# Four transformer-like blocks on eight cores: the gated networks' ends by halves, a folded scale, and idle products at the stage transitions

## The chip, the cores and the metric

The kernel runs on the 8 cores of one Trainium2 chip. Each core has two of the sixteen batch rows (512 tokens of 256 features) and works alone. The metric is the device time of the slowest core in microseconds.

## What is computed

Every stage ends in a residual addition and a normalisation over the 256 features:

```
x = layernorm(x + attention(x))            # softmax attention, 16 heads, causal
x = layernorm(x + ffn0(x))                 # gated network, 704 channels
x = layernorm(x + linear_attention(x))     # gated delta rule, 32 value heads, conv over 4 tokens
x = layernorm(x + ffn1(x))                 # gated network, 2048 channels, 4-bit weights

# ffn0
g = (x @ gate_w.T) * gate_s;  u = (x @ up_w.T) * up_s
out = ((silu(g) * u) @ down_w.T) * down_s  # down_s: one factor for each of the 256 output features
```

## The kernel before

There are four stages, each an `nc.Block` with one instruction stream for each engine: `softmax_attention`, `gated_ffn` "f0", `linear_attention`, `gated_ffn` "f1". At the end of a block every engine executes a DRAIN (it waits for its own instructions) and then meets the others at a barrier. Within a block the engines wait for each other by semaphores, and the order of the work on each engine is written out by hand.

Tokens lie as four tiles of 128 rows, X. A stage needs them transposed, and as a rounded part XH and a rest XL, so that products of numbers in a fast format give f32 accuracy: high with high, high with low and low with high, three products where there would be one. The class `Norm` does the end of a stage for a group u of tiles: `vector_stats` and `vector_var` (DVE, L56 to L69), `gpsimd_rstd` (POOL, L71), `vector_rows` (DVE, L76), `tensor` (TensorE turns the rows, L83), `scalar` (ACT copies the turned rows to XH, and in f0 to XT as well, L93) and `vector_low` (DVE subtracts to get XL, L100). In the softmax attention and the linear attention this runs in two groups of two tiles; in `gated_ffn` it runs once, over all four tiles.

`gated_ffn` loops over blocks of 128 channels (6 in f0, 16 in f1): gate and up products into PSUM banks 0 to 3, activation on ACT, product on DVE, and two blocks later (LAG) the down products into banks 4 to 7, one bank for each tile. `down_half` is signalled after two tiles and after four. DVE then multiplies the sums by `down_s` into `scaled` (f0) and adds them to X in a second instruction; in f1 one instruction does both, with a constant. Before the end POOL of f0 prepares the next stage's first weights (`ahead`).

`linear_attention` is software-pipelined over 16 pairs of heads, with `front`, `step(n)` and `drain`. In its front TensorE projects the first keys, the decay inputs, queries and values; `decays` turns them into decay rows (ACT, DVE); `sums` squares' sums, `rk_cast` spreads the keys' norms, `keys` makes the key products, from which DVE makes the `matrices` (semaphore `mp_done`). In the drain `y_turn_last(t)` turns the last head's rows of tile pair t, DVE gates them (`gated_last`), ACT and DVE split them, and `out_product_last(t)` multiplies them with the output weights. `add_out_last`, the norm and the turning back follow.

In the softmax attention POOL masks each pair of heads (`weigh`, L219), joins the packed 4-bit weights of the last stage, and takes the root for the norm.

## Time and profile before

| | |
|---|---|
| median of 3 runs | 768.07 us (767.8 to 777.31) |
| profiled execution | 768.51 us, span of its slowest core 766.8 us |
| spans of the eight cores | 762.5 to 766.8 us |
| mean granted TensorE clock of that core | 0.952 |
| PE, DVE, ACT, POOL busy | 679.9, 583.5, 437.5, 370.4 us (89%, 76%, 57%, 48%) |

The page cuts the span into 40 slices of 19.2 us; each digit is the busy share in tenths, and PEclk is the granted clock in tenths of full speed:

```profile
PE   5996868579899999999999999999999987849995
PEld 3663756458788888888888888888888877748885
DVE  1694355878898998989989899898998963556554
ACT  1352534256676676766767767677676656314541
POOL 2341524435357474564745647456474453326440
PEclk9998886789999999999999999999999999959998
```

The softmax attention takes slices 1 to 4 (to 77 us), f0 the next one and a half (to 117 us), the linear attention the long middle (to 689 us), f1 the rest. In a timeline row the first number is the start, the second the time that the row's instructions took together, and the bracket behind it the idle time of the engine before it and what ended that.

### The profile page before, as it was taken

To read this page: it belongs to the slowest core of one execution; us is meant where nothing else is said; L and a number is where in the kernel's file an instruction comes from. 1 tells how busy PE (TensorE), PEld (TensorE's weight loads), DVE (VectorE), ACT (ScalarE), POOL (GpSimd) and SP (SyncE) were. 2 spreads that over 40 slices of the span, in tenths; PEclk is the share of its full clock that TensorE was granted. 3 is DMA by queue.
4 is the path that set the end of the run, shared out by engine and by line. 5 is a ranking of instruction groups with operands and counts; after the bars stand their busy time and mean duration, and the time that the engine had idled before them with its cause. 6 is when DMAs were issued, how large, how long until landed. Compare 5 with 4: busy or idle time off the path is not lost. (4 is left out here: it accounts for less than half of the span.)

```text
span 766.8 us, 16041 instructions; the slowest of 8 cores (762.5 to 766.8 us)
## 1 busy us (share of the span) xinstructions
PE 679.9 (89%) x6185; PEld 586.9 (77%) x6185; DVE 583.5 (76%) x1097; ACT 437.5 (57%) x987; POOL 370.4 (48%) x365
## 2 busy tenths in 40 slices
PE   5996868579899999999999999999999987849995
PEld 3663756458788888888888888888888877748885
DVE  1694355878898998989989899898998963556554
ACT  1352534256676676766767767677676656314541
POOL 2341524435357474564745647456474453326440
PEclk9998886789999999999999999999999999959998
DMA  8700001403305135052350513505132006700000
GB/s 244 244 3 2 1 0 32 70 7 64 69 17 84 18 68 82 4 84 16 70 85 1 85 15 70 83 3 83 13 74 56 16 15 101 92 0 1 2 1 28
DMA packets 22987, 38.36 MB, mean 50 GB/s; under 512 B 4800, under 2 KB 11008, under 8 KB 22144
## 3 DMA queue, kind: packets, MB, share of 16 engines
q1 hardware_dynamic: 22912, 37.34, 26.3%
q8 instruction: 50, 0.82, 0.4%
q14 instruction: 25, 0.20, 0.1%
HBM read 36.74 MB, written 0.59 MB: 49 GB/s over the span
## 5 line engine op out<-in xcount | busy, mean ns | idle before, releaser
L1412 DVE SCALAR_TENSOR_TENSOR conv_out<-delta_banks,taps_head,conv_out 128x510 f32<-128x510 f32 (+2 forms) x192 | 139.4, 739 | 6.7 <-ACT conv_out L1216 4.7
L1529 DVE TENSOR_TENSOR y<-delta_banks,c_level 128x512 f16<-128x512 f32 x112 | 77.2, 689 | 27.6 <-PE delta_banks L1796 25.5
L1114 POOL TENSOR_TENSOR y_cols_low<-XT,y_cols_high 128x1024 fp32r<-128x1024 f32 x14 | 33.2, 2369 | 81.8 <-ACT y_cols_high L1240 81.8
L1439 DVE TENSOR_TENSOR delta_matrices<-delta_banks,decay 128x768 f32<-128x768 f32 x64 | 58.2, 952 | 16.5 <-PE delta_banks L1724 15.2
L1682 PE MATMUL delta_banks<-XT_high,w_kqv_high 128*128 128x512 f32 x128 | 56.9, 445 | 6.0 <-PEq L520 3.6
L1216 ACT ACTIVATE conv_out<-delta_banks,taps_head 128x512 f32<-128x512 f32 x64 | 43.9, 686 | 29.3 <-PE delta_banks L1682 29.3
L1312 ACT ACTIVATE x<-delta_banks 128x512 f16<-128x512 f32 x80 | 47.6, 596 | 21.1 <-PE delta_banks L1814 21.0
L1317 ACT ACTIVATE t<-delta_banks 128x512 f16<-128x512 f32 x80 | 48.1, 602 | 11.5 <-PE delta_banks L1814 11.5
L1813 PEld LDWEIGHTS delta_banks<-y,t 128*128 128x128 f16 x640 | 42.4, 99 | 15.9 <-issue 8.3
L1424 DVE TENSOR_TENSOR_SCAN decay<-decays_spread,decay_seeds 128x256 f32<-128x256 f32 x60 | 54.5, 909 | 0.0
L1813 PE MATMUL delta_banks<-y,t 128*128 128x64 f16 x640 | 49.7, 194 | 4.4 <-DVE y L1529 4.0
L1682 PE MATMUL delta_banks<-XT_high,w_kqv_low 128*128 128x512 f32 x128 | 52.3, 409 | 0.0
L1682 PE MATMUL delta_banks<-XT_low,w_kqv_high 128*128 128x512 f32 x128 | 52.2, 408 | 0.0
L1253 ACT ACTIVATE conv_out<-conv_out 128x512 f32<-128x512 f32 x64 | 41.2, 644 | 16.0 <-DVE conv_out L1412 16.0
L1814 PE MATMUL delta_banks<-t,y 128*128 128x64 f16 x640 | 49.2, 194 | 0.0
L1098 POOL TENSOR_TENSOR qk_squares<-conv_out 128x512 f32<-128x512 f32 x32 | 33.3, 1041 | 30.4 <-ACT conv_out L1253 30.4
L1155 POOL TENSOR_SCALAR_AFFINE_SELECT m<-delta_matrices 128x512 f16<-128x512 f32 x32 | 19.6, 637 | 56.9 <-DVE delta_matrices L1439 56.9
L1741 PE MATMUL delta_banks<-w_out_high,y_cols_high 128*128 128x256 f32 x128 | 38.6, 302 | 8.5 <-DVE y_cols_low L1496 4.4
L1833 PE MATMUL delta_banks<-w_solved,delta_matrices 128*128 128x128 f32 x256 | 36.5, 285 | 10.6 <-DVE w_solved L1551 10.6
L1106 POOL TENSOR_TENSOR qk_rnorm<-qk_norm,c_mhalf 128x4 f32<-128x4 f32 x32 | 33.6, 1051 | 20.2 <-ACT qk_norm L1257 20.2
L1833 PEld LDWEIGHTS delta_banks<-w_solved,delta_matrices 128*128 128x128 f32 x256 | 31.1, 191 | 14.0 <-DVE w_solved L1551 13.9
L1814 PEld LDWEIGHTS delta_banks<-t,y 128*128 128x128 f16 x640 | 41.6, 98 | 0.2
(249 smaller groups left out, 2213.3 us busy)
## 6 DMA issues: line engine op xcount, KB each, us to landing
w_kqv_head<-in_w_in SPq DMA_DIRECT2D x16, 512.0 KB, 11.0
decays_spread<-decay_scratch SPq DMA_DIRECT2D x15, 512.0 KB, 9.8
w_z_head<-in_w_in SPq DMA_DIRECT2D x16, 256.0 KB, 5.5
w_out_head<-in_w_out SPq DMA_DIRECT2D x16, 256.0 KB, 10.1
up_words<-in_pg SPq DMA_DIRECT2D x1, 1024.0 KB, 11.0
up_words<-in_pu SPq DMA_DIRECT2D x1, 1024.0 KB, 13.7
up_words<-in_pd SPq DMA_DIRECT2D x1, 1024.0 KB, 14.8
delta_matrices<-in_sg SPq DMA_DIRECT2D x8, 128.0 KB, 5.4
```

Source lines behind the costliest of these rows:

```text
L1216: a.activation(cv[:, ct, :], bank[:, PB[ct], :], ACT.Copy, scale=cw[:, m % 2, ct, 3:4]).then_inc(s["conv_scaled"], 1)
L1253: a.activation(cv[:, ct, :], cv[:, ct, :], ACT.Silu).then_inc(s["silu_done"], 1)
L1312: a.activation(halves(flat(X16), lv, 0), packed(bank[:, XB[0], :], lv), ACT.Copy).then_inc(s["x_kept"], 1)
L1317: a.activation(halves(flat(T16), lv, 1), packed(bank[:, XB[1], :], lv), ACT.Copy).then_inc(s["t_kept"], 1)
L1412: v.scalar_tensor_tensor(acc[:, :, lag:256], raw[:, :, 0:256 - lag], cw[:, m % 2, ct, 3 - lag:4 - lag], acc[:, :, lag:256], ALU.mult, ALU. ...
L1424: v.tensor_tensor_scan(D[:, k, 0:256], by[:, k, :], seed[:, k, 0:256], 0.0, ALU.mult, ALU.add)
L1439: v.tensor_tensor(MP2[:, m % 3, 2 * b:2 * b + 2, part, :], bank[:, keys_bank(m, b, part), 0:384].unsqueeze(1).to_broadcast([P, 2, 384]), D ...
L1529: v.tensor_tensor(Y16[:, lv, :, :].rearrange("p g (b two s) -> p g b two s", two=2, s=1 << lv)[:, :, :, 0, :], bank[:, YB, :].rearrange("p ...
L1682: ins = t.matmul(bank[:, PB[ct], :], a[:, kk, ct * P:ct * P + P], b[:, kk, :], start=kk == 0 and k == 0, stop=kk == 1 and k == 2)
L1813: t.matmul(packed(bank[:, XB[0], o:o + 64], lv), T16[:, g, blocks[k]], halves(Y, lv, 0), start=True, stop=True)
L1814: last = t.matmul(packed(bank[:, XB[1], o:o + 64], lv), Y, halves(T16[:, g, blocks[k]], lv, 1), start=True, stop=True)
L1833: last = t.matmul(bank[:, to, blocks[k]], lhs(k), rhs[:, blocks[k]], start=True, stop=True)
```

## The change

It does five things.

1. `gated_ffn` ends by halves: `Norm` has two groups of two tiles. After each half of the down products DVE adds it to X with one instruction and takes its statistics and variance; POOL takes each half's root; rows, turning, ACT's copies (XT, then XH) and DVE's subtraction go half by half.
2. `down_s` is multiplied into f0's down weights, by POOL in the softmax attention, one block of channels behind each of the last six masks. `down_scale`, `scaled` and its semaphore are gone.
3. `idle_products` issues n matmuls whose results nothing reads. Groups of 2 to 9 stand at the end of the softmax attention (plain f32, 256 columns), at f0's end, in the front, step 0 and drain of the linear attention (512 columns in the fast format).
4. Some groups have waits of their own ahead of them: for `sums_kept`, the statistics or the variance of a half, the kept decay rows, `scanned`, `mp_done`.
5. In the drain `y_turn_last(1)` moves ahead of `out_product_last(0)`.

```diff
+def idle_products(nc, to, weights, columns, n):
+    for _ in range(n):
+        nc.tensor.matmul(to, weights, columns, start=True, stop=True)
...
@@ class Norm
-    def scalar(self, nc, act, pair, columns, u):
+    def scalar(self, nc, act, pair, XH, u, XT=None):
         act.wait_ge(self.s_turned, u + 1)
-        for out in columns:
-            last = nc.scalar.activation(self.part(out, u), self.turned(pair), ACT.Copy)
-        last.then_inc(self.s_high, 1)
+        if XT is not None:
+            nc.scalar.activation(self.part(XT, u), self.turned(pair), ACT.Copy)
+        nc.scalar.activation(self.part(XH, u), self.turned(pair), ACT.Copy).then_inc(self.s_high, 1)
...
@@ softmax_attention, POOL, weigh(j)
+                if UNITS - len(to_scale) <= j < UNITS:
+                    weights, by = to_scale[j - UNITS + len(to_scale)]
+                    pool.wait_ge(s_later, 16 * len(later))
+                    g.tensor_tensor(weights, weights, by, ALU.mult)
...
@@ softmax_attention, TensorE, out_project(b) and turn_rows(b)
                 last.then_inc(s["projected"], 1)
+                if b:
+                    pe.wait_ge(s["sums_kept"], UNITS // 2)
+                    idle(2)
+                    pe.wait_ge(norm.s_step, 3 * b + 1)
+                    idle(2)
+            def idle(n):
+                idle_products(nc, bank[:, SUMS, 0:256], w[:, 0, 0:P], w[:, 1, 0:256], n)
             def turn_rows(b):
                 pe.wait_ge(*before("turn_rows", b))
                 norm.tensor(nc, pe, X, rows_turned(b), c["ident"], b, False)
+                if b:
+                    idle(5)
...
@@ gated_ffn
-        norm = Norm(ctx, nc, name + "_norm", 4)
+        norm = Norm(ctx, nc, name + "_norm", 2, groups=2)
-        tail_banks = bank[:, 0:2, :]
+        tail_banks = [bank[:, 2 * u:2 * u + 2, 0:256] for u in range(2)]
@@ POOL
-            norm.gpsimd_rstd(nc, pool, c["mhalf"], 0)
+            for u in range(2):
+                norm.gpsimd_rstd(nc, pool, c["mhalf"], u)
@@ TensorE
+            def idle(at, n):
+                idle_products(nc, bank[:, at, :], wH[:, 0, 0, :], wH[:, 1, :, :], n)
             if out is None:
-                norm.tensor(nc, pe, X, tail_banks, c["ident"], 0, odd_even)
+                idle(2, 6)
+                pe.wait_ge(norm.s_step, 1)
+                idle(2, 4)
+                pe.wait_ge(norm.s_step, 4)
+                idle(2, 4)
+                norm.tensor(nc, pe, X, tail_banks[0], c["ident"], 0, odd_even)
+                idle(2, 2)
+                norm.tensor(nc, pe, X, tail_banks[1], c["ident"], 1, odd_even)
+                idle(4, 9)
@@ ACT
-                norm.scalar(nc, act, tail_banks, (XT, XH), 0)
+                for u in range(2):
+                    norm.scalar(nc, act, tail_banks[u], XH, u, XT)
@@ DVE
                 dve.wait_ge(s["down_half"], half + 1)
...
-                if down_scale is not None:
-                    v.tensor_tensor(scaled[:, tiles, :], src, down_scale[:, :].unsqueeze(1).to_broadcast([P, 2, 256]), ALU.mult).then_inc(s["scaled"], 1)
-                    dve.wait_ge(s["scaled"], half + 1)
-                    src = scaled[:, tiles, :]
-                    v.tensor_tensor(rows, src, rows, ALU.add).then_inc(s["res"], 1)
...
-            dve.wait_ge(s["res"], 2)
-            norm.vector_stats(nc, dve, X, 0)
-            norm.vector_var(nc, dve, 0)
-            norm.vector_rows(nc, dve, X, 0)
+                v.scalar_tensor_tensor(rows, src, whole_scale, rows, ALU.mult, ALU.add).then_inc(s["res"], 1)
+                dve.wait_ge(s["res"], half + 1)
+                norm.vector_stats(nc, dve, X, half)
+                norm.vector_var(nc, dve, half)
+            for half in range(2):
+                norm.vector_rows(nc, dve, X, half)
             if out is None:
-                norm.vector_low(nc, dve, tail_banks, XH, XL, 0)
+                for half in range(2):
+                    norm.vector_low(nc, dve, tail_banks[half], XH, XL, half)
...
@@ linear_attention, TensorE
+            def idle(at, n, columns=XH):
+                idle_products(nc, bank[:, at, :], columns[:, 0, 0:P], columns[:, 0, :], n)
             def front():
...
                 project(0, V1)
-                for b in range(2):
-                    sums(0, b)
+                pe.wait_ge(decays.s["kept"], 1)
+                idle(WB, 4)
+                sums(0, 0)
+                idle(WB, 3)
+                sums(0, 1)
+                idle(WB, 3)
                 rk_cast(0)
+                idle(WB, 2)
                 for b in range(2):
                     keys(0, b)
+                pe.wait_ge(s["scanned"], 4)
+                idle(XB[0], 4)
+                pe.wait_ge(s["mp_done"], 3)
+                idle(XB[0], 3)
@@ step(n)
                 now(level_left, 0)
+                if n == 0:
+                    idle(XB[0], 5)
                 ahead(project, K)
@@ drain()
                 y_turn_last(0)
+                idle(WB, 5, TR)
+                y_turn_last(1)
+                idle(WB, 2, TR)
                 out_product_last(0)
-                y_turn_last(1)
                 out_product_last(1)
+                idle(WB, 3, TR)
                 for u in range(2):
                     after.tensor(nc, pe, X, after_banks[u], c["ident"], u, True)
+                    idle(YB, 5, TR)
@@ program
+                              [(wd[0:m, i, :], ds[0:m, :]) for i, m in enumerate([P] * 5 + [64])])
```

## Rows read from the trace of the kernel before

**Rows 1.** Busy time by stretch, core 3: us, then engines' busy us (instructions), granted clock, DMA share, GB/s

```profile
75.50:82.20 6.70, 3.57 (x8) 2.40 (x9) 0.69 (x1) 3.84 (x7) 3.55 (x4) 0.50 0.00 0
...
109.70:126.60 16.90, 10.84 (x36) 8.75 (x36) 8.29 (x21) 4.07 (x9) 4.81 (x4) 0.50 0.11 32
...
140.40:150.50 10.10, 5.69 (x27) 4.24 (x28) 7.12 (x11) 1.32 (x2) 5.42 (x6) 0.50 0.38 91
...
672.80:693.20 20.40, 12.57 (x45) 10.63 (x46) 11.22 (x25) 4.18 (x8) 5.48 (x8) 0.50 0.00 0
693.30:758.00 64.70, 64.70 (x370) 56.52 (x369) 35.33 (x60) 28.75 (x59) 26.29 (x26) 1.00 0.01 1
```

**Rows 2.** Timeline: POOL in the last heads of the softmax attention

```profile
62.47 1.27 POOL L223 TENSOR_SCALAR_AFFINE_SELECT sa_exps<-sa_exps 128x512 f32<-128x512 f32 x2
```

**Rows 3.** Timeline (start us, us, engine, line): end of the softmax attention, first gated network

```profile
71.37 0.69 DVE L478 TENSOR_TENSOR X<-sa_banks,X 128x512 f32<-128x512 f32 x1 [4.70 <-PE sa_banks L355]
...
73.43 0.70 POOL L74 TENSOR_TENSOR sa_norm_rstd<-sa_norm_var_eps,c_mhalf 128x2 f32<-128x2 f32 x1 [9.69 <-DVE sa_norm_var_eps L69]
...
74.72 0.67 PE L90 MATMUL sa_banks<-c_ident,X 128*128 128x128 f32 x4 [3.38 <-DVE X L81]
...
76.06 0.69 DVE L103 TENSOR_TENSOR XT_low<-sa_banks,XT_high 128x512 fp32r<-128x512 f32 x1 [1.16 <-ACT XT_high L97]
...
78.63 1.22 PE L636 MATMUL f_banks<-XT_high,f_gate_up_high 128*128 128x512 f32 x2 [3.24 <-ACT f_down_high L659]
```

**Rows 4.** Instructions of the block's end, TensorE's queue: ns min/median/max, first and last start

```profile
L520 PEldq DRAIN  x2: 1048/1538/2027, 113.0 to 757.0; - x2
```

**Rows 5.** Timeline: products whose spacing prices the added ones

```profile
57.27 1.99 PE L355 MATMUL sa_banks<-sa_w_proj,sa_out_cols 128*128 128x256 f32 x8
...
118.54 0.63 PE L1682 MATMUL delta_banks<-XT_high,w_kqv_low 128*128 128x512 f32 x1
...
118.96 0.63 PE L1682 MATMUL delta_banks<-XT_high,w_kqv_high 128*128 128x512 f32 x1
```

**Rows 6.** Timeline: end of the first gated network, start of the linear attention

```profile
105.64 0.69 DVE L720 TENSOR_TENSOR f_down_scaled<-f_banks,f_ds 128x512 f32<-128x512 f32 x1 [1.55 <-PE f_banks L614]
...
112.03 1.97 PE L90 MATMUL f_banks<-c_ident,X 128*128 128x128 f32 x8 [5.71 <-DVE X L81]
...
116.00 1.23 DVE L103 TENSOR_TENSOR XT_low<-f_banks,XT_high 128x1024 fp32r<-128x1024 f32 x1 [3.06 <-ACT XT_high L97]
...
117.55 0.77 PE L1682 MATMUL delta_banks<-XT_high,w_kqv_high 128*128 128x512 f32 x1 [3.55 <-PEq L520]
```

**Rows 7.** Timeline: the linear attention's front on core 3

```profile
127.39 1.09 PE L829 MATMUL delta_banks<-c_ident,qk_squares 128*128 128x128 f32 x8 [0.98 <-ACT qk_squares L858]
...
134.38 0.69 DVE L1429 TENSOR_TENSOR k_unit<-delta_banks,conv_out 128x512 f32<-128x512 f32 x1 [3.08 <-PE delta_banks L1698]
```

**Rows 8.** Timeline: the same place on core 2

```profile
112.53 1.97 PE L90 MATMUL f_banks<-c_ident,X 128*128 128x128 f32 x8 [5.72 <-DVE X L81]
...
125.62 1.09 PE L829 MATMUL delta_banks<-c_ident,qk_squares 128*128 128x128 f32 x8 [1.23 <-ACT qk_squares L858]
```

**Rows 9.** Timeline: drain of the linear attention, start of the second gated network

```profile
671.95 0.69 DVE L1485 TENSOR_TENSOR y_rows<-delta_banks,o_gain 128x512 f32<-128x512 f32 x1
...
676.30 1.05 PE L1767 MATMUL delta_banks<-c_ident,y_rows 128*128 128x128 f32 x4
677.45 0.75 DVE L1492 SCALAR_TENSOR_TENSOR XT<-delta_banks,c_norm_w,silu_z 128x512 f32<-128x512 f32 x1 [3.35 <-issue]
...
680.27 0.55 PE L1741 MATMUL delta_banks<-w_out_high,y_cols_high 128*128 128x256 f32 x1 [2.92 <-issue]
...
689.27 1.19 PE L636 MATMUL f_banks<-XT_high,w_kqv_high 128*128 128x512 f32 x2 [1.68 <-PEq L903]
```

**Rows 10.** Timeline: end of the second gated network

```profile
758.30 1.41 DVE L725 SCALAR_TENSOR_TENSOR X<-f_banks,X 128x512 f32<-128x512 f32 x2 [1.42 <-PE f_banks L614]
...
762.89 1.38 DVE L81 TENSOR_SCALAR X<-X,f_norm_mean_var,f_norm_rstd 128x256 f32<-128x256 f32 x4 [1.12 <-POOL f_norm_rstd L74]
```

More of the change, by code:

```diff
@@ L424, in turn_rows @@
             def turn_rows(b):
-                norm.scalar(nc, act, rows_turned(b), (XH,), b)
+                norm.scalar(nc, act, rows_turned(b), XH, b)
             def nothing(i):
@@ L505, in _, with gated_ffn @@
             steps(score, turn, weigh, nothing, out_project, turn_rows, low_rows)
-def gated_ffn(nc, name, c, X, XT, XH, XL, wgu, wd, scaled_by, sizes, func, gate_scale, up_scale, down_scale, odd_even, out, s_stored, ahead=None, ready=None):
+def gated_ffn(nc, name, c, X, XT, XH, XL, wgu, wd, scaled_by, sizes, func, gate_scale, up_scale, odd_even, out, s_stored, ahead=None, ready=None):
     IT = len(sizes)
@@ L529, in gated_ffn @@
         dH, dL = sb("down_high", [P, RING, 256], F32R), sb("down_low", [P, RING, 256], F32R)
-        norm = Norm(ctx, nc, name + "_norm", 4)
-        names = "w_scaled w_high w_low gated upped gate_kept inter h_high h_low down down_half scaled res passed ahead_high".split()
+        norm = Norm(ctx, nc, name + "_norm", 2, groups=2)
+        names = "w_scaled w_high w_low gated upped gate_kept inter h_high h_low down down_half res passed ahead_high".split()
         s = {k: ctx.enter_context(nc.semaphore(f"{name}_s_{k}")) for k in names}
         block = ctx.enter_context(nc.Block())
-        tail_banks = bank[:, 0:2, :]
+        tail_banks = [bank[:, 2 * u:2 * u + 2, 0:256] for u in range(2)]
         READY = 0 if ready is None else 2
-        if down_scale is not None:
-            scaled = sb("down_scaled", [P, 4, 256])
         if scaled_by is not None:
@@ L716, in _ @@
                 dve.wait_ge(s["down_half"], half + 1)
-                tiles = slice(2 * half, 2 * half + 2)
-                src, rows = bank[:, 4 + 2 * half:6 + 2 * half, 0:256], X[:, tiles, :]
-                if down_scale is not None:
-                    v.tensor_tensor(scaled[:, tiles, :], src, down_scale[:, :].unsqueeze(1).to_broadcast([P, 2, 256]), ALU.mult).then_inc(s["scaled"], 1)
-                    dve.wait_ge(s["scaled"], half + 1)
-                    src = scaled[:, tiles, :]
-                    v.tensor_tensor(rows, src, rows, ALU.add).then_inc(s["res"], 1)
-                else:
-                    v.scalar_tensor_tensor(rows, src, whole_scale, rows, ALU.mult, ALU.add).then_inc(s["res"], 1)
-            dve.wait_ge(s["res"], 2)
-            norm.vector_stats(nc, dve, X, 0)
-            norm.vector_var(nc, dve, 0)
-            norm.vector_rows(nc, dve, X, 0)
+                src, rows = bank[:, 4 + 2 * half:6 + 2 * half, 0:256], X[:, 2 * half:2 * half + 2, :]
+                v.scalar_tensor_tensor(rows, src, whole_scale, rows, ALU.mult, ALU.add).then_inc(s["res"], 1)
[4 more added lines that the diff above has]
+                norm.vector_rows(nc, dve, X, half)
             if out is None:
-                norm.vector_low(nc, dve, tail_banks, XH, XL, 0)
+                for half in range(2):
+                    norm.vector_low(nc, dve, tail_banks[half], XH, XL, half)
 class Unpack:
@@ L1395, in drain @@
                 for u in range(2):
-                    after.scalar(nc, act, after_banks[u], (XH,), u)
+                    after.scalar(nc, act, after_banks[u], XH, u)
             steps(front, step, drain)
```

8 lines of the change are left out of this document (4 added, 4 removed).

## The prediction, made before the change was run

> **What bounds the kernel now.** I read the page's busy shares and 40 slices first. DVE is near nine tenths through the steps of the linear attention, and TensorE is full in the second gated network. The slices that stand out are the joints between stages: there no engine is full, and the granted clock dips. Next I cut the joints into stretches [rows 1]. The reader should compare two columns. The clock is 0.50, the 1.2 GHz level, for 6.7, 16.9, 10.1 and 20.4 us. From 693.3 on it is 1.00 (2.4 GHz), and TensorE is busy 64.70 of 64.70 us. Each low stretch begins after TensorE has waited for a chain of normalisation and transposition on DVE, POOL and ACT, and runs into the next stage. Last I read the timeline of each joint [rows 2 to 10], which says which engine ends last there.
>
> **What one added product costs.** In the full stretch 370 products take 64.70 us, 0.175 us each. Half have 512 columns and half 256, so 512 columns cost 0.233 us and 256 cost 0.117. At the low clock two successive 512-column starts are 118.54 and 118.96, 0.43 us apart [rows 5]. A product of plain f32 operands is two records: eight records of 256 columns take 1.99 us [rows 5]. Less some 0.4 us for the last one's latency and over seven gaps, that is 0.23 us per record, so 0.46 us per product, about 0.85 at the low clock. The Trainium skill, page "TensorE: Matmul & The Clock Gate", section "Back-to-back issue gap", gives about 131 ns per matmul of 512 columns in a sustained stream. By that the five f32 products (ten records) would take 1.3 us instead of 2.3 and term A would be -0.6 instead of +0.4. The trace disagrees with 233 ns, and I use the trace.
>
> The added products stand in PE's queue, so real products behind them wait, and so does the end of a block. The DRAIN ahead of the barrier at the first network's end starts at 113.0 and takes 1048 ns [rows 4], which is until the transposes of 112.03 plus 1.97 end [rows 6]. A group after the last transposes is therefore free only until the last DVE subtraction is over.
>
> **A. Softmax attention's end: +0.4.** Six scalings of down weights go onto POOL behind affine selects. The selects of heads 14 and 15 run back to back, 1.27 us for both [rows 2]. One scaling of 128x256 goes between them. A select of twice that size takes 0.64, a normalisation multiply on DVE about 0.35, so I bound it by 0.3 and 1.3. Half of it shows, since TensorE takes the second select's result some 0.6 us after it ends: +0.25. The others fit into POOL's idle time (48% busy on the page).
> The two pairs before the transposes run while the normalisation does (71.37 to 74.72), about 0.9 us each warm, and are free. The five behind the transposes start at 74.72 + 0.67 = 75.39 and end at 77.7, while DVE ends at 76.06 + 0.69 = 76.75 [rows 3]: +0.95. In return the first network starts warm. Now it starts at 78.63 and has the low clock until 82.2 [rows 1, 3], 3.6 us. All of it halved would give 1.8, but the first two products of low weights come from POOL at a fixed time, which eats about half: -0.85. Together +0.35. If the group ran at the low clock it would end at 79.6, +2.9.
>
> **B. First network's end: -3.2.** Half 0 goes down to 105.64 [rows 6]. The chain of one half can be read at the softmax attention's end, which has the same shape: add at 71.37, power at 73.43, so 2.06 us to the power, 0.70 for it, then 0.56 to the first transpose, 0.67 for four [rows 3]. DVE does half 0's add, statistics and variance 105.64 to 107.6, half 1's to 109.6. Half 0 is then normalised to 110.4 and half 1, whose power ends at 110.4 to 110.8, to 111.3. Transposes of half 1 end at 111.9, ACT's two copies of 0.6 at 113.2, DVE's subtraction at 113.95. Nine products from 111.9 take 2.1 and end at 114.0, level with it. Before, DVE ended at 116.00 + 1.23 = 117.23 and the next stage's first product came at 117.55. So it comes at 114.3. Of the 3.2, the separate scaling (0.69 twice) is 1.4 at most; the rest is the overlap of halves. At the low clock the nine take 3.9, to 115.9: then -1.6. The groups of six, four and four before the transposes are 3.3 us of products in 3.7 us of waiting, so they delay the first transpose by at most 0.1.
>
> **C. The linear attention's front: -2.1.** It now runs cold for the first 9 us of its 9.84 before the cast of the decays at 127.39 [rows 1, 6, 7]. There is a natural trial. On core 2 the same distance, from the network's transposes to the cast, is 125.62 - 112.53 = 13.09; on core 3 it is 127.39 - 112.03 = 15.36 [rows 6 to 8]. So a partly warm front is worth at least 2.3. Warm all through, twelve 512-column products save 12 x 0.195 = 2.3 and the decays' projection perhaps 1.7, 4.0 at most. Take 3.3. Against it stand the new wait for the copied decay rows, some 0.3, and the four products ahead of the first sums, 0.93: the sums, their square root on POOL and the cast back to PE are what DVE waits 3.08 us for at 134.38 [rows 7]. That leaves 2.1, and since it is below 3.08 all of it reaches DVE. The other groups (3, 3, 2, then 4 and 3) stand in waits for POOL and DVE that are longer than they are.
>
> **D. Step 0: -1.4.** The low stretch of 10.1 us [rows 1] holds twelve 512-column projections that ACT and DVE wait for, 2.3 us at most. The gap between keys and DVE's matrices is only partly filled, so the clock may still fall for a while; the group of five ahead of the projection then costs up to 0.9. Bounds 0 and -2.3.
>
> **E. Drain: -3.5.** The last output rows are scaled at 671.95 + 0.69 = 672.64 but turned only at 676.30, behind twelve output products for the other half; DVE's gating follows at 677.45, and the products of the second half at 680.27 [rows 9]. The diff puts the turn ahead of those products. It then ends at 673.3, and gating comes at 674.1, behind DVE's two subtractions, 3.3 us earlier. The first half's products, pushed behind the turn and a group of two, end near 675.1 warm or 676.3 cold, where they now end at 676.3. DVE's add, statistics and subtraction after them set the second half's start: 677.4 or 678.6 instead of 680.27. Its own twelve products take 2.7 cold and 1.45 warm. Through the norm of the second half that is -4.0 all warm, -2.8 with the first half cold, -1.6 if nothing warms. Take -3.5. The three and five products around the transposes lie in DVE's time, but the last five end 0.15 us before DVE's last subtraction, and 0.8 after it if cold.
>
> **F. Second network's first products: -1.6.** It starts at 689.27 and is cold to 693.2 [rows 1, 9]; TensorE bounds it from then on, so warmth is worth half of 4.0, 2.0, at eight chances in ten.
>
> **G. Its end: -0.5.** The halved chain from 758.30: variance of half 1 at 762.2, power to 763.0 to 763.3, rows to 763.8. Now the rows end at 762.89 + 1.38 = 764.27 [rows 10]. Bounds -0.2 and -0.6.
>
> Sum: +0.35 - 3.2 - 2.1 - 1.4 - 3.5 - 1.6 - 0.5 = -11.95. The profiled execution took 768.51, span 766.8 and 1.7 around it, so it becomes 756.6. The median of the runs, 768.07, lies 0.4 lower: 756.1, said as 756.0. The steps between C and E are the same work bound by DVE, so a shift passes through them unchanged.
>
> **Rivals.**
> All warm, 752: the ends of A to F together, 0 - 3.3 - 3.0 - 2.2 - 4.0 - 2.0 - 0.6 = -15.1, and perhaps 1 us of a fourth, shorter low stretch. For it: the groups nearly fill B. Against it: D and E leave gaps of 2 to 3 us with nothing in them. Chance 0.15.
> The clock falls anyway, 760: only the structure works. Halves and the moved turn remain, B -2.4, E -2.8, G -0.5; C gives 1.5, D and F 0.5 each: -8. For it: the low level lasts several us each time it begins [rows 1], and a small group need not prevent it. Chance 0.22.
> The other side, 774: the groups themselves run at the low clock and become the bound. Their place is behind the last transposes (A +2.9, B +0.9 instead of -3.2 with all groups cold), before the sums of C (+2.0) and before E's block end (+0.8, with the moved turn still giving 1.6). With D 0, F 0, G -0.5 the sum is +4.5, and up to +7 if C's other groups show too. It decides from the point where most groups start after the clock has already fallen. Against it: groups begin at once behind dense work in B and E, where the clock is still 1.00. Chance 0.05.
> The load itself lowers the level, 772: if added products made the chip grant less through the long full stretch, each tenth off the clock costs 64.7 / 9 = 7.2 us there [rows 1], and two tenths, 64.7 / 4 = 16.2, turn -12 into +4. Rows show 1.00 in that stretch while all eight cores do the same. The Trainium skill, page "TensorE: Matmul & The Clock Gate", section "Seeing it yourself", warns of 13/16 of the clock once three cores of a die run dense matmuls. By that rule 64.7 us would become 79.6, but the trace disagrees. Chance 0.03.
>
> **The numbers.** Forecast 756, own range 753 to 759, chance 0.55. The range reaches over the two near rivals and the bounds of A, C and E: 751.5 to 763. Two per cent, about what a measurement of this kernel can tell from no change, is 15.4 us, the line at 752.7. Only the all-warm case passes it, partly: faster 0.14, within 2% 0.84, slower 0.02.
>
> **What would show it.** B: first product of the linear attention about 3.2 us earlier against the last down product, and the block-end DRAIN of TensorE ending before or after DVE's. C: cast to start under 7 us, DVE's wait at the unit keys still above zero. E: the turn ahead of the output products, DVE's gating within 2 us of the scaled rows. Clock: low stretches of 16.9 and 20.4 gone or broken into pieces of a few us. The forecast is wrong if those stretches remain whole, or if TensorE's DRAIN ends last at all three joints by over 1 us.

## The result, and the profile after

The changed kernel takes 759.82 us (median of 4 runs, 759.63 to 760.85), against 768.07 before: ratio 0.9889, 95% interval 0.9843 to 0.9934. That is 8.5 us less (5.1 to 12.1), inside two per cent. The forecast was 756.0, -11.95 by its sum. The time lies inside the wide range of 751.5 to 763, but 0.8 us above the forecast's own range of 753 to 759. The profiled execution took 759.64, with a span of 757.9 us on the slowest core, against 766.8. In some executions the cores of one die get a lower clock and take longer; these are left out of every time and ratio here.

The page's first lines and its 40 slices, of the changed kernel:

```profile
PE 693.6 (92%) x6272; PEld 597.2 (79%) x6272; DVE 584.1 (77%) x1098; ACT 437.9 (58%) x989; POOL 377.5 (50%) x373
...
PE   5997898779899999999999999999999988879996
...
PEclk9999999979999999999999999999999999989998
```

TensorE is busy 13.7 us more: that is the added products, less what products gain when they run at 2.4 GHz. The dips of the clock at the joints are shallower, not gone. "Warm" means at a granted clock of 1.00 (2.4 GHz) from here on, "cold" or "low" at 0.50 (1.2 GHz). The same by stretch, core 0 of the changed kernel (columns as in [rows 1]):

```profile
79.50:82.90 3.40, 3.31 (x8) 2.64 (x9) 0.00 (x0) 1.62 (x4) 2.42 (x4) 0.51 0.00 0
112.00:122.00 10.00, 8.20 (x49) 6.59 (x48) 7.49 (x14) 5.28 (x11) 4.96 (x6) 1.00 0.20 55
137.60:141.00 3.40, 3.39 (x15) 2.77 (x16) 2.81 (x5) 0.63 (x1) 3.32 (x3) 0.50 0.00 0
666.60:670.00 3.40, 3.40 (x15) 3.21 (x16) 2.00 (x3) 1.15 (x2) 0.19 (x1) 0.50 0.00 0
673.50:676.90 3.40, 3.40 (x15) 3.00 (x14) 2.47 (x7) 0.00 (x0) 0.75 (x1) 0.50 0.00 0
684.00:748.00 64.00, 64.00 (x366) 55.85 (x365) 36.62 (x61) 29.18 (x59) 28.82 (x28) 1.00 0.00 1
```

The linear attention's front, 0.50 before, is 1.00 now; the 20.4 us of low level in the drain have become two pieces of 3.4; and one piece is left in the first network's start and one at the start of step 0 (of 10.1 before). Outside these rows this core has pieces of 3.4 us at 65.9 and 646.1, one of 6.6 in the last normalisation, and one of 10.2 us at 158.0, late in step 0, where the kernel before has 6.8 us (164.2 to 171.0 on its core 3). The end of the linear attention on two cores of the same execution shows what such a piece does. Core 0:

```profile
665.78 0.69 DVE L1510 TENSOR_TENSOR y_rows<-delta_banks,o_gain 128x512 f32<-128x512 f32 x1
666.53 1.07 PE L1792 MATMUL delta_banks<-c_ident,y_rows 128*128 128x128 f32 x4 [2.39 <-DVE y_rows L1510]
667.25 1.20 PE L30 MATMUL delta_banks<-t_last 128*128 128x512 f32 x2
668.25 0.41 PE L1766 MATMUL delta_banks<-w_out_high,y_cols_high 128*128 128x256 f32 x1
668.46 0.42 PE L1766 MATMUL delta_banks<-w_out_low,y_cols_high 128*128 128x256 f32 x1
...
670.67 0.69 DVE L1526 TENSOR_TENSOR X<-delta_banks,X 128x512 f32<-128x512 f32 x1 [2.07 <-PE delta_banks L1766]
...
675.29 0.69 DVE L1526 TENSOR_TENSOR X<-delta_banks,X 128x512 f32<-128x512 f32 x1 [0.27 <-PE delta_banks L1766]
```

Core 3:

```profile
665.21 0.69 DVE L1510 TENSOR_TENSOR y_rows<-delta_banks,o_gain 128x512 f32<-128x512 f32 x1
665.96 0.66 PE L1792 MATMUL delta_banks<-c_ident,y_rows 128*128 128x128 f32 x4 [2.40 <-DVE y_rows L1510]
666.37 0.71 PE L30 MATMUL delta_banks<-t_last 128*128 128x512 f32 x2
666.91 0.31 PE L1766 MATMUL delta_banks<-w_out_high,y_cols_high 128*128 128x256 f32 x1
667.06 0.28 PE L1766 MATMUL delta_banks<-w_out_low,y_cols_high 128*128 128x256 f32 x1
...
668.55 0.69 DVE L1526 TENSOR_TENSOR X<-delta_banks,X 128x512 f32<-128x512 f32 x1 [0.52 <-PE delta_banks L1766]
```

The turn comes behind the scaled rows at once, where it stood 4.35 us behind them [rows 9]. But from it to the first residual add are 4.14 us on core 0 and 2.59 on core 3: the first half's products start 0.21 us apart on core 0, 0.15 and then 0.12 on core 3. TensorE had waited 2.4 us with nothing to do ahead of the turn on both.

Cores differ, so from here distances between two marked instructions are taken on each core of the profiled execution, and the median of the eight is given. The marks that come back most are these. "Barrier" is from the softmax attention's last residual add to the first network's first product. "First network's end" is from its last down product to DVE's last low rows (the subtraction that makes XL). "Cast to keys" is from the cast of the decays to the unit keys. "Step 0" is from its first `level_left` product to that of step 1. "Drain" is from DVE's gating of the second half to the last low rows of the linear attention. By the parts of the forecast:

| part | forecast | measured |
|---|---|---|
| A softmax attention's end and the first network | +0.35 | +1.54 |
| B first network's end | -3.2 | -3.58 |
| C front | -2.1 | -1.64 |
| D step 0 | -1.4 | -0.82 |
| E drain | -3.5 | -1.74 |
| F second network | -1.6 | -1.77 |
| G its end | -0.5 | -0.57 |
| sum | -11.95 | -8.6 |

Steps 1 to 15 are unchanged within 0.05 us. The 3.3 missing us are in A, C, D and E, less the little that B, F and G gave beyond their forecast. A sum of medians need not be the change of the span: the median span of the eight cores fell by 10.0 us (764.3 to 754.3), that of the slowest by 8.9.

### The profile page after: what moved, and what is told of

Read it like the earlier page. It is cut to its first block and busy times, and to the rows that moved or that the text cites. A ratio compares the mean times of both kernels' runs of the same rounds, so it can differ in the third digit from the quotient of the medians.

```text
span 757.9 us, 16226 instructions; the slowest of 8 cores (751.1 to 757.9 us)
## 1 busy us (share of the span) xinstructions
PE 693.6 (92%) x6272; PEld 597.2 (79%) x6272; DVE 584.1 (77%) x1098; ACT 437.9 (58%) x989; POOL 377.5 (50%) x373
## 5 line engine op out<-in xcount | busy, mean ns | idle before, releaser
L1139 POOL TENSOR_TENSOR y_cols_low<-XT,y_cols_high 128x1024 fp32r<-128x1024 f32 x14 | 33.2, 2368 | 81.9 <-ACT y_cols_high L1265 81.9
L1707 PE MATMUL delta_banks<-XT_high,w_kqv_high 128*128 128x512 f32 x128 | 55.0, 430 | 1.0 <-ACT v_rows L1291 0.7
L1707 PE MATMUL delta_banks<-XT_high,w_kqv_low 128*128 128x512 f32 x128 | 50.7, 396 | 0.0
L1870 PEld LDWEIGHTS delta_banks<-w_solved,delta_matrices 128*128 128x128 f32 x256 | 31.1, 191 | 14.1 <-DVE w_solved L1576 14.0
```

Source lines behind the costliest of these rows:

```text
L1707: ins = t.matmul(bank[:, PB[ct], :], a[:, kk, ct * P:ct * P + P], b[:, kk, :], start=kk == 0 and k == 0, stop=kk == 1 and k == 2)
L1870: last = t.matmul(bank[:, to, blocks[k]], lhs(k), rhs[:, blocks[k]], start=True, stop=True)
```

## Experiments

**Theories.** Clock: the low level still comes back wherever TensorE is left waiting, and that is what A, D and E lack. Queue: the groups stand in front of real work, and DVE's order holds the second half back.

**1. No groups.** All calls of `idle` gone, their waits kept.

> All groups of products that nothing reads are gone; halves, folded scale, moved turn and the added waits stay. Distances are medians over eight cores. Both theories: barrier after the softmax attention 0.76 earlier (residual add to first network's first product 7.26 instead of 8.02), first linear-attention product to the cast back to about 9.8 from 6.30, cast to unit keys back to about 7.1 from 8.90, first network's end unchanged at 7.5. They part in the drain, from the gating of the second half to the last low rows, now 13.17. Clock theory (the shortfall is the low level coming back in the gaps that no group fills): all twenty-four products are cold, 13.5 to 14.0, the second network's span 69.4, step 0 33.0, the time 763.5 to 764.5. Queue theory (the groups of two and three stand in front of real work and cost that): 12.0 to 12.3 in the drain, the time 762 to 763.

Measured: ratio 0.9937 (0.9917 to 0.9957), 762.8 us. Barrier 7.25, first product to cast 9.85, cast to keys 7.32, step 0 32.73, drain 12.48. Two forecasts missed: the first network's end took 7.81 instead of 7.5, and the second network 70.4 instead of 69.4. So structure alone gives 4.8 us. The drain lies between the two theories: groups cost it something, and the clock alone isn't it. From the forecast's view of C, the cast to keys is the price of the wait alone: 7.32 - 6.99 = 0.33.

**2. DVE's order in the drain; no five in the softmax attention.**

```
                 gated_last(1)
+                y_low_last(1)
                 add_out_last(0)
...
-                y_low_last(1)
```

> Two edits that are read apart. Drain: DVE does the low part of the second half of y ahead of the residual add of the first half, where it is idle for 2.07 us. Queue theory: the 2.2 us gap between the two halves of the output products is DVE's own order and goes; gating to last low rows falls from 13.17 to 11.2 to 11.7. Clock theory alone (the order is not the term): at most -0.5, because the add then comes later by the 0.67 of the subtraction. Softmax attention's end: the five products behind the transposes go; add to first network's product falls from 8.02 to 7.26 by both; if those five were what keeps the first network warm on three of eight cores, its length to the last down product rises from 27.9 to 28.4, else it stays. Time 757.0 to 757.8 by the queue theory, 759.0 by the clock theory.

Measured: 0.9868 (0.9822 to 0.9915), 758.9, the clock theory's time. Drain 12.00, in neither theory's range; but of its cores three have 11.26, where cores 3, 5 and 7 of the changed kernel have 11.24 to 11.39 with the old order. On these cores the first half's products are warm in both kernels, and the three of the new order have no low piece in the drain at all, those of the old one a piece of 3.4 us in the second half. So DVE's order was worth nothing: the add comes 0.78 later and the second add 0.47 sooner after it. The median fell because fewer cores were low. The barrier fell to 7.25 as both said, and the network took 27.52 instead of 27.86 (cores from 27.3 to 29.4): the five cost 1.1 and gave nothing on the median.

**3. Fewer groups.** The pairs, the front's first four groups, the drain's two and three gone.

> Gone: the two pairs during the softmax attention's last normalisation, the front's four, three, three and two ahead of the sums, the cast of r and the keys (the added wait stays), and the drain's two and three around the output products (the groups of five stay). Queue theory: cast to unit keys 8.90 to 7.0 to 7.3; drain from the gating of the second half 13.17 to 12.0 to 12.3; softmax attention's end unchanged. Clock theory: the front's gain is half taken back, because the clock falls during the sums and the cold projections of step 0 give +0.8 (32.15 to 33.0); drain 13.2 to 13.8. Time 757.0 by the queue theory, 759.5 by the clock theory.

Measured: 0.9876 (0.9839 to 0.9914), 759.26. Cast to keys 7.31: those groups cost 1.59. Step 0 32.09, not 33.0: they bought nothing there. Drain 12.18 on six cores, as the queue theory said. These have two low pieces of 3.4 us in it, like five cores of the changed kernel, which take 13.1 to 13.3: so the groups of two and three cost about 1.0 there. The other two cores have one piece only, in the second half, and take 10.97. The end of the softmax attention missed both forecasts: the five, now behind a wait without products, ran low and the barrier went to 9.64, 2.39 above 7.25.

**4. Gaps filled, two groups doubled.** `idle(WB, 5, TR)` ahead of the second turn to 14, the two gone, 8 between the output products; nine to eighteen; five to ten.

> Drain: five products ahead of the turn of the second half become fourteen, the two behind it go, eight are put between the two halves of the output products. Clock theory: the twenty-four products run at 1.00 on all cores and gating to last low rows falls from 13.17 to 11.3, as on the three undisturbed cores. Queue theory: it stays within 0.5 of 13.17 or grows, since the eight stand in front of the second half. First network's end: nine behind the last transposes become eighteen; if TensorE's block end decides there, last low rows to the linear attention's first product grows from 0.48 by 2.1, if not by less than 0.5. Softmax attention's end: five become ten; add to the first network's product grows from 8.02 by 2.3, and the first network's 27.9 falls to 26.7 if it starts warm. Time about 761.5 by the clock theory, 763 by the queue theory.

Measured: 0.9916 (0.989 to 0.9942), 762.0. Drain 10.97 on all eight cores, and none has a low piece in it. With twenty products more than in experiment 3, in front of the same real ones, it is 1.2 shorter. So products in front of real work are not what those 1.2 us were: the clock was. Of the 2.2 us that the changed kernel's drain takes beyond 10.97, the queue thus has 1.0 and the clock 1.2. The other two edits price a group that nothing covers. Nine more add 2.04, 0.227 each; five more f32 products add 2.16, 0.43 each. The first network did not start warm on all cores, as the clock theory had it: its median is 28.0, with 26.7 on three cores.

**5. Fold undone**, the scale applied to each half on DVE again, no scalings on POOL.

> The changed kernel with the fold alone undone: the channels' scale is applied by a DVE multiply for each half ahead of its residual add, and the six POOL scalings in the softmax attention are gone. Two theories of what the fold was worth. If each multiply of 0.69 lies on the chain of halves: last down product to last low rows grows from 7.46 by 1.4 (both) and the softmax attention up to its last sums loses the 0.33 it had gained, so the time is about 1.0 longer than the changed kernel. If the first half's multiply is covered by the wait for the second half: 7.46 grows by 0.7 and the time by 0.4. Everything behind stays.

Measured: 0.9891 (0.9876 to 0.9906). First network's end 8.91 instead of 7.46, so both multiplies lie on the chain, and the fold is 1.45 of B's 3.58. DVE of that kernel, core 0:

```profile
106.27 0.69 DVE L752 TENSOR_TENSOR f_down_scaled<-f_banks,f_ds 128x512 f32<-128x512 f32 x1 [1.55 <-PE f_banks L634]
106.99 0.69 DVE L754 TENSOR_TENSOR X<-f_down_scaled,X 128x512 f32<-128x512 f32 x1
...
108.87 0.69 DVE L752 TENSOR_TENSOR f_down_scaled<-f_banks,f_ds 128x512 f32<-128x512 f32 x1
109.58 0.69 DVE L754 TENSOR_TENSOR X<-f_down_scaled,X 128x512 f32<-128x512 f32 x1
```

From 106.27 to 110.31 DVE has no gap: it is the bound, so nothing covers the first multiply. Yet the time is that of the changed kernel, 759.8. The 0.33 that the scalings were to have cost up to the last sums does not show: these come at 63.5 without them, at 62.9 with them, and cores differ by 2 us. Step 0 took 30.66 instead of 32.15 and the drain 12.35 instead of 13.17, though their code is the same. The same stretches of step 0, on core 0 of the changed kernel, on core 0 of this one, and on core 0 of version b (experiment 8):

```profile
158.00:168.20 10.20, 8.33 (x55) 7.32 (x55) 6.62 (x11) 2.69 (x5) 0.00 (x0) 0.50 0.44 47
...
138.90:142.30 3.40, 3.40 (x16) 2.25 (x15) 3.33 (x6) 0.61 (x1) 3.40 (x4) 0.50 0.00 0
159.30:166.10 6.80, 5.11 (x48) 4.38 (x48) 5.22 (x10) 1.56 (x3) 0.00 (x0) 0.50 0.17 12
...
151.90:158.70 6.80, 4.68 (x42) 4.11 (x43) 5.17 (x11) 1.09 (x2) 0.00 (x0) 0.50 0.04 9
```

The piece of 3.4 us at the start of step 0 costs this kernel nothing: core 0 of this kernel has it and takes 30.66, core 4 has none and takes 30.67. What decides is the piece late in the step. On each core of every kernel of this case, wherever it is 6.8 us long behind a start that is warm or low for 3.4 us at most, the step takes 30.6 to 30.7; where it is 10.2 or 13.7 us, 31.1 to 33.2. The changed kernel has 10.2 or 13.7 on all eight cores, this one 6.8 on seven. Why its length differs between kernels with the same code there stays open. It is worth 1 to 2 us, so small ratios between such kernels say little.

**6. Turn put back; the nine gone.**

> Two edits, read apart. Drain: the turn of the second half of y stands behind the first half's output products again, the group of two is gone. If the move itself is the gain: last scaling to gating 2.08 goes back to 4.5 to 5.5 (5.50 before), and gating to last low rows falls from 13.17 to 10.5 to 11.5; both together about 1.5 to 2.5 longer than now. If the move only shifted the waiting: both together stay at 15.3. First network's end: the nine products behind the last transposes are gone. If those nine keep the clock up in the linear attention's front: first product to cast grows from 6.30 towards 9.85, by 2.0 to 3.5, while low rows to first product falls by 0.16. If the six, four and four ahead of the transposes are enough for that, it stays at 6.3.

Measured: 0.9934 (0.9914 to 0.9954). Last scaling to gating 5.49 and gating to low rows 11.49, together 16.99, as before the change, though its cores differ (14.9 to 17.3) and those of the kernel before do not. On the median the whole of E is the moved turn: it gives 1.74 with the groups as they are, 2.43 without any (experiment 1, 14.56). Without the nine the front took 6.30 on four cores, 7.5 on two and 8.97 on two: they are insurance that half of the cores need.

**7. Version a.** Groups that delay real work and the front's wait out, drain filled as in 4.

> The changed kernel with the groups that delay real work taken out (softmax attention's end, front ahead of the sums with the wait for the decay rows, the drain's two and three) and the drain's gaps filled (fourteen ahead of the second turn, eight between the halves of the output products). Sum of terms read so far, against the changed kernel: softmax attention's end -0.77 and first network -0.34, cast to unit keys -1.9 (back to 6.99), drain -2.2 (10.97), step 0 within 0.1. Together -5.2: 754.6. If terms do not add, because the clock without the front's groups is low through the projections of step 0, at most +0.9 on that: 755.5.

Measured: 0.9835 (0.9792 to 0.9878). Keys 6.99, drain 10.97, step 0 30.66. E is now 13.05 against 16.99, -3.94. The drain of this kernel, core 0:

```profile
660.01 3.45 PE L30 MATMUL delta_banks<-t_last 128*128 128x512 f32 x14
663.09 0.69 DVE L1506 TENSOR_TENSOR y_rows<-delta_banks,o_gain 128x512 f32<-128x512 f32 x1
663.84 0.65 PE L1788 MATMUL delta_banks<-c_ident,y_rows 128*128 128x128 f32 x4 [0.38 <-DVE y_rows L1506]
...
666.47 0.69 DVE L1522 TENSOR_TENSOR X<-delta_banks,X 128x512 f32<-128x512 f32 x1 [0.55 <-PE delta_banks L1762]
```

The fourteen end 0.38 before the turn can start, and turn to add is 2.63, as on core 3 of the changed kernel, where that half was warm. The softmax attention's end and the first network missed: barrier 7.66 instead of 7.25, network 27.98, together 0.25 less than the changed kernel's instead of 1.11. The time missed too. Its three executions took 758.2, 758.0 and 752.8, where 754.6 was forecast. In the first, the profiled one, core 1 had a low stretch of 13.7 us in step 15 (TensorE busy 12.0 of them), which none of its seven neighbours had. It took that step to 53.95 from 49.2. What set it off stays open. Step 0 is at 30.66 although four products stand where version b has sixteen: five of its cores have a late piece of 6.8 us.

**8. Version b.** Version a, and the edits below. Of them the last one in the code is not in the expectation: the eight products between the halves are gone, and nine stand behind the second half.

```
-                idle(XB[0], 4)
+                idle(XB[0], 16)
...
+                y_low_last(1)
+                next_low(1)
                 add_out_last(0)
...
+                add_out_last(1)
+                dve.wait_ge(s["added"], N * 2)
+                after.vector_stats(nc, dve, X, 1)
+                after.vector_var(nc, dve, 1)
                 after.vector_rows(nc, dve, X, 0)
...
                 out_product_last(0)
-                idle(WB, 8, TR)
                 out_product_last(1)
+                idle(WB, 9, TR)
```

and `idle(1)` ahead of the last turn and the last projection of the softmax attention.

> As the kernel with the groups taken out and the drain's gaps filled, and three more edits. Front: sixteen products instead of four while DVE forms the decay matrices; if the clock is what step 0 loses, step 0 takes 30.7 on most cores (32.15 now), else 32.1. Drain: DVE does the second half's residual add and statistics while POOL takes the power of the first half, and the second half's low part ahead of the first add; if DVE's order is the drain's bound once the clock is up, gating to last low rows is 9.9, else 10.97 or more. Softmax attention: one product in each of the two gaps around the last turn of the rows; if that keeps the clock up, last sums to residual add is 5.2 to 5.6 on all cores (5.2 on half of them, 6.8 on the others now), else it grows by 0.3. Time 751.5 if all hold, 754.6 if none does.

Measured: 0.9808 (0.9791 to 0.9824), 753.3. Step 0 is 30.67 and the last sums to the add 5.22 on all eight cores, where the changed kernel had 5.21 to 7.23. The DVE order lost: 11.60. Two subtractions ahead of the first add make it come 2.65 after the gating instead of 1.28, and the norm of the first half waits for the second's statistics. Core 0:

```profile
666.08 2.20 PE L30 MATMUL delta_banks<-t_last 128*128 128x512 f32 x9
...
668.73 0.73 DVE L87 TENSOR_SCALAR X<-X,out_norm_mean_var,out_norm_rstd 128x256 f32<-128x256 f32 x2
...
669.20 0.83 PE L96 MATMUL delta_banks<-c_ident,X 128*128 128x128 f32 x4 [0.91 <-DVE X L87]
```

The nine are over at 668.28, and DVE normalises the first half's rows only from 668.73. So the nine don't hold the transposes up; these wait for DVE.

**9. Version c**, DVE's order as in the changed kernel.

> The version with the groups that delay real work taken out, the drain's gaps filled, sixteen products during the decay matrices and one product in each of the two gaps of the softmax attention's end; DVE's order in the drain as in the changed kernel. If the two DVE moves are what made the drain 11.60 there, it is 10.97 again and the time is 0.6 below that version's 753.5: 752.9. If something else did (the nine products ahead of the last transposes), it stays near 11.6 and 753.5.

Measured: 0.9797 (0.9784 to 0.981), 752.4; drain 10.97. This version takes back the DVE moves and the nine products together, so the number alone doesn't part them; the rows of version b do, and show DVE. Step 0 is 30.67 on six cores and 31.1 on the two (3 and 4) whose late piece is 10.2 us.

**10. Version d.** Pairs back, three behind the transposes, four at the start of the first network:

```
+            if out is None:
+                idle_products(nc, bank[:, 7, :], XH[:, 0, 0:P], XH[:, 0, :], 4)
             for i, m in enumerate(sizes):
```

> As that, and the softmax attention's end gets its two pairs back, three products behind the transposes instead of five (they should end level with DVE's last subtraction), and four products of 512 columns at the start of the first network, where TensorE waits about 1 us for ACT. Clock theory of the missing 0.85: the network's start is warm on all cores, first product to last down product 26.7 instead of 27.7, the barrier unchanged at 7.25 to 7.35 (plus what the four hold up, at most 0.3): 1.0 less, 752.0. Queue theory: warmth buys nothing there, POOL's low weights set the pace, and the added products cost 0.3 to 0.9: 753.3 or more.

Measured: 0.9785 (0.9773 to 0.9798), 751.5, the only version clear of two per cent. Residual add to the network's last down product is 33.94 against 34.83, -0.89. The start of the first network, version c, core 0:

```profile
73.28 0.67 PE L96 MATMUL sa_banks<-c_ident,X 128*128 128x128 f32 x4 [3.38 <-DVE X L87]
77.19 1.22 PE L658 MATMUL f_banks<-XT_high,f_gate_up_high 128*128 128x512 f32 x2 [3.23 <-ACT f_down_high L689]
```

And version d, core 6:

```profile
73.56 1.46 PE L30 MATMUL sa_banks<-sa_w_qkv 128*128 128x256 f32 x6
74.39 0.69 DVE L109 TENSOR_TENSOR XT_low<-sa_banks,XT_high 128x512 fp32r<-128x512 f32 x1 [1.16 <-ACT XT_high L104]
76.00 1.15 PE L30 MATMUL f_banks<-XT_high 128*128 128x512 f32 x4 [0.97 <-PEq L127]
76.98 0.72 PE L664 MATMUL f_banks<-XT_high,f_gate_up_high 128*128 128x512 f32 x2
...
79.01 0.73 PE L664 MATMUL f_banks<-XT_high,f_gate_up_low 128*128 128x512 f32 x2 [0.85 <-POOL f_down_low L590]
```

The three f32 products (six records) end at 75.02, level with DVE's 75.08, so they hold up no block end. The four fill the wait for ACT, and the first network runs at full clock on all cores, down to the 0.85 us wait for POOL that the forecast had named. Which of the three edits the warmth needs was not tried apart; three cores of the changed kernel had it without the four. Step 0 is 30.67 on five cores and 31.7 to 31.9 on the three whose late piece is 10.2 us. Against before this version is 16.5 us shorter (15.5 to 17.4), twice the change's gain, with the same real work.

**11. The front's four alone.**

> The changed kernel without the three products ahead of the second sums, the three ahead of the cast of r and the two ahead of the keys; the wait for the decay rows and the four behind it stay. Cast to unit keys is 8.90 now, 7.31 without any of the groups and 6.99 without the wait too. If the four alone delay the sums by their own length and the other eight are hidden, as forecast, it is 8.9 still. If the four cost 0.93 at most and the later ones the rest, it is 8.1 to 8.3.

Measured: 0.989 (0.9877 to 0.9904), 759.2; cast to keys 8.25. Against 7.32 the four cost 0.93; the later groups 0.65. The changed kernel, core 6:

```profile
127.89 1.01 POOL L1131 TENSOR_TENSOR qk_rnorm<-qk_norm,c_mhalf 128x4 f32<-128x4 f32 x1 [1.54 <-ACT qk_norm L1282]
128.07 1.03 PE L1715 MATMUL delta_banks<-c_one,qk_squares 128*128 128x96 f32 x8
128.88 0.94 PE L30 MATMUL delta_banks<-XT_high 128*128 128x512 f32 x3
129.66 0.60 PE L1723 MATMUL delta_banks<-c_ident,qk_rnorm 128*128 128x128 f32 x4
...
130.30 0.69 DVE L1454 TENSOR_TENSOR k_unit<-delta_banks,conv_out 128x512 f32<-128x512 f32 x1 [4.24 <-PE delta_banks L1723]
```

POOL's power is over at 128.90, and the cast could start; but TensorE has both groups of three and the second sums to do first, and starts the cast at 129.66.

## Why the prediction missed

The mechanisms that it named showed: the first product to the cast takes 6.30 us, under its 7; DVE still waits at the unit keys (4.24 us on core 6); the gating comes 1.38 us after the scaled rows are done; and the long low stretches are broken into pieces. Two of its readings need a correction. Not every low stretch of [rows 1] began behind a normalisation: that of 140.4 began while TensorE waited for DVE's decay matrices, and that of 672.8 while it waited for the last head's rows. And the "fourth, shorter low stretch", which only the all-warm rival counted, grew instead of going (D).

**A.** The price of the five was right: +0.77, forecast 0.95, and 0.43 per product where it said 0.46. The failed term is the warm start of -0.85. Cores 1, 5 and 7 had it (26.67 against about 27.4 when cold from the start), but on cores 0, 2, 4 and 6 the level fell after the first products (28.2), and on core 3 it fell too (27.5). Between the group's end and the first product there were 1.85 us without work, and then a wait for POOL. Core 0:

```profile
77.54 0.72 PE L657 MATMUL f_banks<-XT_high,f_gate_up_high 128*128 128x512 f32 x2 [1.85 <-ACT f_down_high L688]
```

POOL's scalings can't be read: of the +1.54, 0.42 lie ahead of the residual add, and that part is 5.2 us on some cores and 6.5 to 7.2 on others in the changed kernel and in the kernel before. Versions b, c and d, with one product in each of its two gaps, have 5.22 on every core, so what varies there is the clock, not POOL.

**B.** Right, -3.58 against -3.2, for both reasons. On core 6 DVE's block end is over at 114.7, TensorE's at 114.8: the nine are level with it, as sized. Without any groups the term is -3.39 (experiment 1), so the groups give 0.2; the fold gives 1.45, all of its 1.4 instead of "at most"; the halves give the rest, 1.9.

```profile
L540 PEldq DRAIN  x2: 2030/2246/2462, 112.4 to 748.7; - x2
...
L540 DVEq DRAIN  x2: 725/748/771, 113.9 to 754.8; - x2
```

This answers to [rows 4]; the later pair belongs to the second network.

**C.** The warmth was right, -3.55 against -3.3, the wait, 0.33 against 0.3, and the four, 0.93 against 0.93. The failed step is "the other groups stand in waits for POOL and DVE that are longer than they are". Each was compared with a wait by itself. They share one: two groups of three and the second sums, 2.4 us (127.30 to 129.66 on core 6), stand in the 1.6 us from the first sums to the end of POOL's power. Cost 0.65.

**D.** -0.82 for -1.4, within bounds of 0 and -2.3. The warm start of the step is worth -2.3, the bound itself: version b has it on all eight cores with the late piece at 6.8 us, as it was before the change. The term expected its loss in the partly filled gap between keys and matrices. A piece of 3.4 us did come back there on every core, but where the late piece is 6.8 us it costs nothing (experiment 5). The failed step is that the late low stretch of step 0 was not in the term. It grew from 6.8 us to 10.2 or 13.7 on every core, and took back 1.5. Sixteen products in the gap (versions b, c, d) removed the early piece on all 24 cores, and left the late one at 6.8 us on 19; with the changed kernel's four in it, that is so on 22 of 64 cores of eight kernels. So the short late piece goes along with the filled gap more often, but the filled gap doesn't ensure it. What sets its length stays open.

**E.** The largest miss, -1.74 for -3.5. The forecast had three values: -4.0 all warm, -2.8 with the first half cold, -1.6 if nothing warms. All warm measured -3.94. Two steps failed. One is the choice between the bounds. The cause of the low level was seen ("E leaves gaps of 2 to 3 us") and the value taken was yet near the top; on five of eight cores both halves' products lost clock. That is 1.2 us (experiments 3 and 4). The other is the price of the groups. The forecast let the three "lie in DVE's time" and counted the two as a push of the first half that costs nothing where warm. Together they cost 1.0 on the cold cores: from the turn to the first output product are 1.72 us on core 0 and 0.95 on core 3, and 0.90 without the two. The bound "if nothing warms" was off as well: without any group the drain is cold and gives -2.43 (experiment 1).

**F, G.** -1.77 and -0.57 against -1.6 and -0.5: right.

The rival at 760 said that the clock falls anyway. Its total came close, not its terms: it gave B -2.4, C -1.5, E -2.8, F -0.5. B and F kept their clock, and E lost more than it allowed, partly to its groups. "The load itself" can't be blamed: experiment 4 added most and its cores' mean clock is 0.982 to 0.989, where experiment 1, with none, has 0.945 to 0.962. A lower level did appear once. In the profiled execution of experiment 1 cores 2 and 3, not the others, ran the second network at a third level. Core 3:

```profile
690.00:760.00 70.00, 67.92 (x353) 60.64 (x351) 34.30 (x63) 26.84 (x52) 23.74 (x23) 0.81 0.00 1
```

The stage took 76.5 and 76.4 us on these two, where the others took 69.0 to 70.4. Their spans were 766.4 and 765.1, and the execution took 768.2 us, where the other nine took 762.4 to 764.2. It had no added products, so these can't be the reason. The Trainium skill, page "TensorE: Matmul & The Clock Gate", section "Seeing it yourself", states a 13/16 limiter that takes the whole die once a third core runs dense products. The level agrees; that only two cores of a die showed it, and none in the other kernels' profiled runs, doesn't.

## What to carry to other kernels

In this kernel products that nothing reads paid in the drain only when they bridged its waits from end to end: last scaling to low rows is 0.7 longer with the groups as they were than with none (15.24, 14.56), and 1.5 shorter with the gaps filled (13.05). Ahead of real work they cost what reaches past the wait: the front's four all of their 0.93 us, the next eight 0.65 of about 1.9. A 512-column product that nothing covers costs 0.23 us. Before adding them, list for each wait what already stands in TensorE's queue until the awaited event, and size the group to end just before it; whatever stays partly bridged came out differently core by core here, and the cold value is the safer forecast for it. A median can also change through a stretch whose code nobody touched (step 0, experiment 5), so read the clock there before crediting an edit. A queue order that helps an idle engine on paper (DVE's in version b) must be followed to the engine that waits on it next.

## What the runs showed of the hardware

The low level came in stretches of 3.4 to 20.5 us, and in pieces of 3.4, 6.8, 10.2 or 13.7 us where groups stood. The same code met it on some cores and not on others of one execution: step 0 took from 30.6 to 33.2 us in the kernels with groups, by the length of its late piece. One stretch of 13.7 us fell in step 15 on one core of version a, and on one of experiment 6, with TensorE busy for 12.0 us of it, and cost 4.8 us of that core's step. Version d has no low piece at any joint between stages or in the drain, but keeps one of 6.8 or 10.2 us late in step 0, one of 3.4 us at about 640, and one in the last normalisation. Its eight spans still differ by 3.5 us (746.4 to 749.9). Up to the softmax attention's last residual add they differ by 2.3, and the longer late piece of step 0, on cores 1, 5 and 6, is another 1.0 to 1.3.
